# Reordering the start of a windowed-attention and expert kernel: two-transfer scatters, later moved rows, three weight splits moved to mid-attention

## What was changed

Each tile's slopes go out in two transfers of four blocks in place of four of two, into a diagonal layout with its two halves apart, which the load reads as two pieces per partition; `features` keeps the top in partitions 0 to 63 for every j. SyncE waits for x and the projection weights and issues two weight loads ahead of the first two clears. Both first scatters and three diagonal loads are issued ahead of the moved rows. The first query product goes ahead of the first low part on TensorE, ScalarE's order ahead of attention changes, VectorE's mask of the first two tiles goes behind the first slopes, and the three splits in attention go from behind half tiles 1 to 4 to behind half tiles 7 to 10.

```diff
-    HIGH_AT = [1, 2, 3]
-    LOW_AT = [2, 3, 4]
+    HIGH_AT = [7, 8, 9]
+    LOW_AT = [8, 9, 10]
...
             for b in range(2):
-                for f in range(2):
-                    row = (2 * (t % 2) + b) * P + (b ^ f) * HB
-                    to = bass.AP(tensor=diag_dram.tensor, offset=row * 2 * NH * HB,
-                                 ap=[[2 * NH * HB + NH, HB], [NH * HB, 2], [1, NH]])
-                    eng.dma_start(to, parts[b * HB:(b + 1) * HB, t, :, f, :].bitcast(F32)
-                                  ).then_inc(parts_out[t % 2], 16)
+                to = bass.AP(tensor=diag_dram.tensor, offset=(2 * (t % 2) + b) * 2 * P * NH * HB,
+                             ap=[[NH * HB + NH, HB], [HB * NH * HB, 4], [1, NH]])
+                eng.dma_start(to, parts[b * HB:(b + 1) * HB, t].rearrange("p a f h -> p (a f) h").bitcast(F32)
+                              ).then_inc(parts_out[t % 2], 16)
...
                 sp.wait_ge(s["zeroed"], 1)
+                for loaded in (*x_loaded, s["proj_loaded"]):
+                    sp.wait_ge(loaded, 16)
+                for n in range(2):
+                    load_weights(n)
                 for r in range(2):
                     sp.dma_start(diag_dram[r], diagonal[:, 0].bitcast(F32)).then_inc(s["cleared"], 16)
-                for n in range(FIRST_RAWS):
+                for n in range(2, FIRST_RAWS):
                     load_weights(n)
...
-                    sp.wait_ge(parts_out[t % 2], 64 * (t // 2 + 1))
+                    sp.wait_ge(parts_out[t % 2], 32 * (t // 2 + 1))
...
-                    sp.dma_start(diagonal[:, j % ND].bitcast(F32), diag_dram[2 * (t % 2) + j % 2]
+                    src = bass.AP(tensor=diag_dram.tensor, offset=(2 * (t % 2) + j % 2) * 2 * P * NH * HB,
+                                  ap=[[NH * HB, P], [P * NH * HB, 2], [1, NH * HB]])
+                    sp.dma_start(diagonal[:, j % ND].rearrange("p (a n) -> p a n", a=2).bitcast(F32), src
                                  ).then_inc(diag_loaded[j % ND], 16)
...
-                move_rows()
                 sp.wait_ge(s["cleared"], 32)
+                sp.wait_ge(s["cleared_odd"], 32)
                 sp.wait_ge(s["parts_ready"], 1)
                 spread(sp, 0)
-                load_diagonal(0)
-                load_diagonal(1)
-                sp.wait_ge(s["cleared_odd"], 32)
                 spread(sp, 1)
-                for j in range(2, NJ):
+                for j in range(3):
+                    load_diagonal(j)
+                move_rows()
+                for j in range(3, NJ):
...
-                    if j == 2:
+                    if j == 3:
                         for n in range(NRAW, NSTAGED):
                             load_weights(n)
...  ScalarE (bottom_features) and VectorE (top_features) alike:
-                    nc.scalar.activation(features[other, j % NF, w], away[own, j // 2 % 2, w], ACT.Identity,
+                    nc.scalar.activation(features[HB:P, j % NF, w], away[own, j // 2 % 2, w], ACT.Identity,
-                    V.tensor_scalar(features[own, j % NF, w], ...
+                    V.tensor_scalar(features[0:HB, j % NF, w], ...
...  ScalarE's program ahead of attention
                 turned_rows(1)
+                weights_low_first(2)
                 weights_high(3)
-                weights_low_first(2)
                 queries(1)
-                for n in range(4, EARLY):
-                    weights_high(n)
-                    weights_low_first(n - 1)
-                weights_low_first(EARLY - 1)
+                weights_low_first(3)
+                weights_high(4)
+                weights_low_first(4)
+                weights_high(5)
                 for j in range(2):
                     bottom_features(j)
+                weights_low_first(5)
+                weights_high(6)
+                weights_low_first(6)
...  TensorE's program ahead of attention
                 turn_rows(0)
+                queries(0)
                 weights_low_first(0)
-                queries(0)
                 weights_low_first(1)
                 sum_keys(0)
...  VectorE
-                    step_of(V.tensor_tensor(at, at, over(phase[:, tiles], of), ALU.add))
+                    seq(V.tensor_tensor(at, at, over(phase[:, tiles], of), ALU.add))
+
+                def inside(tiles):
+
+                    at, ok = pos[:, tiles], valid[:, tiles]
+                    seq.wait()
                     step_of(V.tensor_scalar(ok, at, 0.0, None, ALU.is_ge))
...
                 samples(slice(0, 2))
                 slopes(0)
+                inside(slice(0, 2))
                 extremes(slice(0, 2))
```

More of the change, by code:

```diff
@@ L631, in bottom_features @@
                 def bottom_features(j):
-                    w, own, other = (slice(0, window(j)[3] * P), slice(j % 2 * HB, (j % 2 + 1) * HB),
-                                     slice((1 - j % 2) * HB, (2 - j % 2) * HB))
+                    w, own = slice(0, window(j)[3] * P), slice(j % 2 * HB, (j % 2 + 1) * HB)
                     act.wait_ge(s["away_ready"], j // 2 + 1)
@@ L1221, in top_features @@
                         dve.wait_ge(s["exponents"], SLOTS_BEFORE[j - NF + 1])
-                    V.tensor_scalar(features[own, j % NF, w], away[own, j // 2 % 2, w], kmax[own, j // 2:j // 2 + 1], 0.0,
+                    V.tensor_scalar(features[0:HB, j % NF, w], away[own, j // 2 % 2, w], kmax[own, j // 2:j // 2 + 1], 0.0,
                                     ALU.subtract, ALU.min).then_inc(s["top_ready"], 1)
```

## What the kernel has to compute

```python
# per core: x is 1024 x 128, H = 8 heads of D = 16, S = 33 strides
x = x + attn(layernorm(x));  x = x + moe(layernorm(x))
# attn
wp = silu(x @ w_wave + b_wave); freq, phase, decay = means over heads of sigmoid/tanh/sigmoid of wp
q  = silu(x @ w_query + b_query);  qk = einsum('blhd,d->blh', q, key_weight)
sample_pos = centers + stride * freq + phase          # stride in -16..16
values = x[clip(int(sample_pos), 0, L - 1)];  rel = abs(stride) * freq
attn = softmax(where(valid, qk * rel * SCALE, -inf)) * exp(-rel / decay) * valid, divided by its sum
out  = einsum(values, attn);  out = silu((out * se(out)) @ w_out)
# moe: a shared expert and the best 2 of 8 experts, hidden 512, silu; fp32 accuracy
out = shared(x) + sum over the two chosen experts of gate * expert(x)
```

## The kernel as it stood

| what | before |
|---|---|
| time, median of 3 runs | 222.58 us (221.89 to 223.76) |
| the profiled execution, its own time | 224.65 us |
| its span on the slowest core | 223.0 us (the eight cores 217.5 to 223.0) |
| TensorE / VectorE / ScalarE busy | 203.5 / 160.5 / 157.5 us |
| expert hidden subtract on VectorE, 128x512 | 0.81 us each |
| expert hidden activation on ScalarE, 128x512 | 0.60 us each |
| first exponent of attention starts | 35.63 us |
| chain of waits, share by engine | TensorE 74%, SyncE's queue 6%, DMA 5%, VectorE 5% |

### One profiled run, no edit

One profiled execution on the slowest core, in us unless ns is written; L12 is line 12 of the kernel. 1 busy time (PEld: TensorE's weight loads), 2 busy tenths in 40 slices (PEclk: granted clock), 3 DMA queues, 4 the chain that ended last, 5 costly groups with the idle time before them and its releaser, 6 DMA issues.

```text
span 223.0 us, 4879 instructions; the slowest of 8 cores (217.5 to 223.0 us)
## 1 busy us (share of the span) xinstructions
PE 203.5 (91%) x1317; PEld 148.4 (67%) x1317; DVE 160.5 (72%) x405; ACT 157.5 (71%) x291; POOL 57.1 (26%) x53
## 2 busy tenths in 40 slices
PE   6997955769999899979899999999999999999993
PEld 2964423547777546657568668888887888888882
DVE  6635787848878874796559679999888556666662
ACT  2357384976999476978397777779578777777760
POOL 4306020210202100200023455477222303333332
PEclk9999796988999999999999999999999999999999
DMA  4999515665445323220347011011110311111301
GB/s 141 256 262 215 157 31 182 193 190 148 142 111 186 95 99 95 97 91 9 64 157 255 0 49 49 16 36 47 47 50 3 96 47 51 47 47 47 96 3 47
DMA packets 15053, 22.03 MB, mean 99 GB/s; under 512 B 6146, under 2 KB 7715, under 8 KB 15027
## 3 DMA queue, kind: packets, MB, share of 16 engines
q1 hardware_dynamic: 14497, 21.45, 33.6%
q10 hardware_dynamic: 530, 0.26, 0.4%
HBM read 18.01 MB, written 2.79 MB: 93 GB/s over the span
## 4 chain that ended last, share of the span: by engine, by line
PE 74%; SPq 6%; DMA 5%; DVE 5%; issue 5%; ACT 3%; DVEq 0%; POOL 0%; ACTq 0%; POOLq 0%
PE bank L844 10%; PE bank L931 8%; PE bank L947 8%; PE bank L953 8%; PE bank L952 8%; PE bank L932 7%; PE bank L933 7%; PE bank L864 6%; DMA diagonals<-parts 3%; SPq L380 3%; DMA operands<-diagonals 2%; PE bank L763 2%; PE bank L769 2%; PE bank L794 1%; PE bank L887 1%
## 5 line engine op out<-in xcount | busy, mean ns | idle before, releaser
L1363 DVE TENSOR_TENSOR operands<-weightT,operands 128x512 fp32r<-128x512 f32 x72 | 57.6, 810 | 24.7 <-ACT operands L708 23.2
L704 ACT ACTIVATE weightT<-bank 128x512 f32<-128x512 f32 x72 | 43.5, 604 | 19.1 <-PE bank L933 18.4
L844 PE MATMUL bank<-operands 128*128 128x512 f32 x144 | 41.5, 424 | 8.2 <-DMA operands<-diagonals 6.7
L708 ACT ACTIVATE operands<-bank 128x512 fp32r<-128x512 f32 x72 | 43.2, 600 | 0.0
L551 POOL TENSOR_TENSOR acc<-acc,work 128x512 f32<-128x512 f32 x15 | 27.2, 1814 | 54.8 <-DVE work L1386 54.6
L844 PEld LDWEIGHTS bank<-operands 128*128 128x128 f32 x144 | 26.4, 197 | 20.4 <-issue 16.0
L931 PE MATMUL bank<-xT_hi,w_hi 128*128 128x512 f32 x72 | 29.3, 407 | 0.5 <-ACT operands L708 0.5
L952 PE MATMUL bank<-operands,w_hi 128*128 128x512 f32 x72 | 28.7, 398 | 0.0
L947 PE MATMUL bank<-operands,w_hi 128*128 128x512 f32 x72 | 28.6, 397 | 0.0
L932 PE MATMUL bank<-xT_lo,w_hi 128*128 128x512 f32 x72 | 28.5, 397 | 0.0
L933 PE MATMUL bank<-xT_hi,w_lo 128*128 128x512 f32 x72 | 28.5, 396 | 0.0
(11 more groups left out here) (223 smaller groups left out, 300.4 us busy)
## 6 DMA issues: line engine op xcount, KB each, us to landing
operands<-diagonals SPq DMA_DIRECT2D x16, 512.0 KB, 3.9
work<-gates_by_expert SPq DMA_DIRECT2D x16, 256.0 KB, 3.2
stage<-in_w SPq DMA_DIRECT2D x10, 256.0 KB, 8.5
diagonals<-operands SPq DMA_DIRECT2D x4, 512.0 KB, 9.1
sums<-in_w SPq DMA_DIRECT2D x4, 256.0 KB, 5.0
moved<-in_w SPq DMA_DIRECT2D x3, 256.0 KB, 4.5
diagonals<-parts SPq DMA_DIRECT2D x32, 4.0 KB, 2.5
moved<-xn SPq DMA_DIRECT2D x1, 420.0 KB
```

The costliest lines, as they stand in the source:

```text
L704: nc.scalar.activation(hid[:, n % NHID], ups[n % len(ups)][:], ACT.Silu)
L708: nc.scalar.activation(hid_hi[:, m % 2, k], ups[n % len(ups)][:], ACT.Silu).then_inc(s["hidden_hi"], 1)
L844: ins = nc.tensor.matmul(turn[n % NX][:], features[:, j % NF, cols], diagonal[:, j % ND, a * NH * HB:(a + 1) * NH * HB], start=a == 0, sto ...
L1363: V.tensor_tensor(hid_lo[:, m % 2, k], hid[:, n % NHID], hid_hi[:, m % 2, k].bitcast(F32), ALU.subtract).then_inc(s["hidden_lo"], 1)
```

## Expected

The prediction took the road of the slopes (VectorE's parts, the scatter, the diagonal load) to bound the kernel from the early low parts to the third half tile: 222.6 - 5.8 + 1.0 = 217.8 us, range 215.3 to 221.3.

## Timing with the edit

Faster: a run takes 0.6% less time than it did.

The changed kernel takes 221.13 us (median of 7 runs, 220.61 to 221.30) against 222.58 us before (median of 7 runs): a ratio of 0.994 with a 95% interval of 0.9916 to 0.9965. It is faster, by 1.45 us. Forecast were 217.8 us: the time lies just inside the range given, which ended at 221.3 us, but the gain is less than a third of the 4.8 us, and a change within 1%, which came, had been given a chance of 0.16.

What follows compares the result with a forecast made beforehand.

Steps and rivals of the forecast that it cites:

- The price of moving the three weight splits: Dense chain of the first half: three splits, about 0.8 us of VectorE and 0.6 of ScalarE each, counted as 1 us lost.
- the 4.2 us of all three splits: Dense chain, in the slower case: three splits of 1.4 us each lengthen it in full, less 1 us of waits saved.
- the gain of 5.8 us in front: Early low parts to third half tile: 2.5 us from the first exponent plus 3.3 us from two later waits.
- 2.5 us of an earlier first exponent: Start of attention: first diagonal some 5 us earlier, but last low parts behind ScalarE's bottom features, so first exponent near 33.1 us.
- 3.3 us of later waits for diagonals: TensorE's waits of 1.21 and 2.07 us for two later diagonals should go, as TensorE is nearly full afterwards.
- The strongest way to a slower kernel: Bottom features hold the last low parts, first exponent stays near 35.6 us, splits cost in full: 225.8 us; slower, chance 0.06.

## Review

### Why the prediction was right in direction and wrong in size

The direction was right and so was the cause of the gain: the diagonals, the tables of slopes that go through DRAM, delayed the first exponents (the first matmuls of attention), and the change brought them earlier. The price of moving the three weight splits into the middle of attention was also near: 1 us forecast, 1.15 us measured on every core. That is in part luck, as the 1 us was picked between nothing and the 4.2 us of all three splits and not added up from steps. The wrong step is the gain of 5.8 us in front, which the prediction took from 2.5 us of an earlier first exponent and 3.3 us of later waits for diagonals that should go in full, "since TensorE is nearly full afterwards". The median core reached the first dense product (the first matmul of the dense steps that are threaded through attention) only 2.3 us earlier: 0.9 us at the first exponent and 1.4 us from there on.

1. **That the later waits would come back in full was the step that failed.** The prediction added up TensorE's waits for diagonals as if nothing else bound that stretch. With the diagonals early and the splits put back to their old place, the waits fell from 4.6 to 0.3 us on the median core, and the stretch from the first exponent to the first dense product stayed as it was (39.94 against 39.97 us): the 3.3 us came to nothing there. VectorE's program had taken their place: on the six cores where that stretch took 39.6 to 40.1 us VectorE waited for no other engine in it (0.0 us), against 1.1 us on the median core before. The 1.4 us that the stretch did lose came with the splits, three VectorE subtracts of 0.68, 0.69 and 1.21 us, moved behind it (39.94 to 38.55 us). Leaving out one VectorE step for six tiles as well took off another 1.3 us (37.26 us, and the time fell to 219.43 us, ratio 0.9861), where the same cut in the kernel before took off 0.6 us. The prediction had VectorE busy for 12.0 of 14 us ahead of this point, but used it only for the price of the splits. In the changed kernel itself seven cores waited between 0 and 2.15 us for diagonals and all took 38.4 to 38.7 us.

2. **The waits were read from the slowest core and taken for all.** That core waited 6.7 us for diagonals and had its first exponent at 35.63 us, in an execution of 224.65 us where the median was 222.58; the median of the eight cores was 4.6 us and 33.45 us. The forecast of the first exponent, 33.1 us, was near the 32.55 us of the median core, but from 33.45 us that is 0.9 us of gain and not 2.5, and the first diagonal landed 2.8 us earlier on the median core, not 5. On the slowest core of the changed kernel the later waits didn't go at all: its first exponent came at 31.45 us, but it still waited 4.5 us for diagonals behind it, 3.73 us of them for the fourth. The slowest core's span did fall from 223.0 to 219.6 us between the two profiled executions, yet the median time fell by 1.45 us.

3. **The splits' price was right, but not seen as the other half of the gain.** Moving them costs 1.15 us behind the first dense product (33.20 against 32.05 us, the same on all cores): TensorE waits 0.5 us longer for ScalarE, behind a high part of 0.62 us, and 0.6 us longer for VectorE, behind a low part of 0.69 us. The other two splits lengthen none of TensorE's waits there. And the move makes room on VectorE ahead of the product. The room is worth something only once the diagonals are early: moved alone, the splits made the kernel slower (ratio 1.0072, 1.0042 to 1.0103). All the rest of the change without them was worth nothing that can be told from zero (ratio 0.9987, 0.9968 to 1.0005). Both together give 0.994.

4. **The strongest way to a slower kernel, late first exponents and the splits' full length on top, didn't come about.** ScalarE's bottom features did move ahead of the last low parts, and the last low part waited 1.33 us for ScalarE, but the first exponent started at 31.45 us on the slowest core and not near 35.6.

So the main cause of the measured 1.45 us: the earlier diagonals and VectorE's lighter program bring the first dense product 2.3 us forward on the median core, VectorE's program (0.4 us of waits for other engines in that stretch) allows no more, and the splits' new place in the dense chain takes 1.15 us back. That leaves 1.15 us on the median core. How the slowest core, which the time counts, makes 1.45 us of it is not shown: in the one profiled execution of the changed kernel it was held up by diagonals, and the two next ones by a lower clock. Not settled either is why the splits moved alone cost 1.5 us, when the median core shows 0.7.

### What to carry to other kernels

A wait that a profile shows can give back only what lies between it and the next limit: before adding waits up, look at the engine that is over 80% busy beside them, ask whether its program would fill the stretch by itself, and how long that engine itself waited for others: one that waits for nobody is the limit as soon as the first wait is gone. Read the stages of all cores, not of the slowest alone, when the waits come from transfers. Two moves that each gain nothing, or lose, can gain together when two limits lie close, so try them apart and together.

### What the runs showed of the hardware that was not expected

**VectorE and GpSimd get in each other's way.** A VectorE step of 0.61 us took 1.46 us when it began 0.4 us into a GpSimd subtract of 1.52 us, and ended 0.34 us after it; on all eight cores it took 1.46 or 1.47 us. The Trainium skill, "SBUF — State Buffer", section "SBUF: two separate sides", states that the two share a port pair as an exclusive lock when VectorE's instruction runs in a two-port mode or reads two inputs from SBUF; the one that starts first holds it for the whole instruction, and the other waits. The case agrees for this pair of rows; in which mode the step runs is not in them. Not every overlap cost time: VectorE steps of 0.34 and 0.35 us that read PSUM took no longer during the next such subtract. With the three subtracts moved from VectorE to GpSimd the kernel lost the gain of the change (ratio to the kernel before 1.0009 in place of 0.994); on one core GpSimd's subtracts lengthened VectorE's steps by 0.85, 0.36 and 0.63 us.

**The clock fell behind a wait of 2.1 us on some cores and not on others.** With the splits put back, TensorE waited 2.10 us for VectorE ahead of the first dense product. On four cores its granted clock then fell from 1.00 to 0.50, the lower of its two levels (1.2 and 2.4 GHz), and the stretch up to the expert stage took 32.9 us; on another core with the same wait it stayed at 1.00, and the stretch took 32.03 us. In the changed kernel, with a wait of 1.15 us, it fell there on no core.

**The clock can fall in the fullest stretch.** In the changed kernel's profiled execution, two cores took 2 us longer than the others in the expert stage (114.9 and 115.0 us, against 112.8 to 113.4), with TensorE busy all the time. Busy time of core 4 by stretch; the third number from the right is the granted clock:

```profile
116.00:120.00 4.00, 4.00 (x17) 2.79 (x16) 3.84 (x6) 3.09 (x6) 1.30 (x1) 0.94 0.58 184
120.00:125.00 5.00, 5.00 (x18) 3.52 (x17) 2.51 (x5) 3.02 (x6) 1.61 (x2) 0.81 0.00 0
125.00:130.00 5.00, 5.00 (x17) 3.18 (x16) 4.25 (x5) 3.03 (x6) 2.22 (x2) 0.81 0.32 54
130.00:140.00 10.00, 10.00 (x47) 8.31 (x45) 8.20 (x12) 7.34 (x14) 3.06 (x3) 0.93 0.18 29
```

The clock was 1.00 on that core up to 116 us, and fell with TensorE busy for the 4 us of the first row, to a value between its two levels of 1.2 and 2.4 GHz (0.50 and 1.00). In the kernel before's profiled execution no core lost time there (112.85 to 112.94 us). One execution doesn't show whether the change brings this on.
